# First loads in the order of the first batch's needs, second values made three steps later, statistics paced anew, and experts' gates spread from 128 rows

## The chip, the cores and the metric

The kernel runs on all 8 cores of one Trainium2 chip. Each core gets the whole input, rolled so that its own four of the 32 batches come first; it computes the first attention for all 32 batches and the later layers for its own four (the quantised layer also runs over all batches, for the maxima that its scales need). No core waits for another. The metric is the device time in microseconds (us) of the slowest core. Each core has TensorE (PE; its weight loads are listed as PEld), VectorE (DVE), ScalarE (ACT), GpSimd (POOL) and SyncE (SP, which only issues transfers); 16 DMA engines carry the transfers of all queues (q1 is SP's, q10 is ACT's, q0 is POOL's).

## The reference, cut to what matters

```
x = x + L0_xattn(layernorm(x), ctx)      # 32 batches x 128 tokens x 128, 16 heads of 8, no mask
x = x + L0_ffn(layernorm(x))             # 8-bit fake quantisation, scales from global maxima
x = x + L1_xattn(layernorm(x), ctx)      # the same attention, masked
x = x + L1_ffn(layernorm(x))             # 16 experts + 1 shared
   logits = x @ gate_w.T ; sel = top4(logits + expert_bias) ; g = softmax(logits[sel]) scattered to 16 columns
   out = swiglu_shared(x) + sum_e g[:, e] * swiglu_e(x)
```

## The kernel before, in words

**Layout.** A chunk is 4 batches (512 tokens). For each chunk c, four pieces of TensorE work make the operands of the first attention: K (keys, from the context), V (values, from the context), XT (the normalised input turned) and Q (queries from XT). `PIECES` (line 214) gives each piece a step; `at_step` groups them; `order` numbers them. Steps run from -12 to 37 (line 229 on); in step s each engine does its share for several batches in flight: scores of batch s, exponentials of batch s-3, and so on. Every engine has its own instruction list in this order, and semaphores tie the lists together.

**One step of the first layer.** TensorE makes the scores of batch s in two halves (line 550), and after each half VectorE takes row maxima (line 869, written M(s,0) and M(s,1) in what follows). From step 3 on both halves use the same two banks, so scores and maxima alternate. The maxima are turned on TensorE (line 581), negated on ScalarE, and sent by a 4 KB DMA (line 757) into the operand `QDW` of the transposed scores (line 569), which follow three steps later. ScalarE takes the exponentials (line 744), TensorE multiplies with the values (line 596).

**Pieces.** TensorE does a piece at the end of its step (line 515 XT, 519 K, 522 V, 526 Q). From the fifth piece on, a piece waits until ScalarE has kept all earlier pieces (`kept`) and VectorE has made the low halves of all earlier K and Q pieces (`low`); they share bank 5, except V of chunk 1, which has bank 6. Chunk 0 is made in steps -9 to -6 (K, V, XT, Q), chunk 1 in steps 0 (K and V), 1 (XT) and 2 (Q), chunk 2 in steps 3 to 6, and so on.

**Statistics.** VectorE takes mean and variance of one batch with line 827 and line 831. `stats_step` (line 230) sets the step of each batch: batches 0 to 7 in steps -12 to -5, then two a step in steps 0 to 2, then one a step, 11 steps ahead of the batch's own step. GpSimd normalises a whole chunk at once (lines 416 to 424) as soon as its four batches have statistics; chunk 0 alone is normalised on VectorE (line 899).

**First loads.** SP issues X chunk 0, context chunk 0, X chunk 1, context chunk 1. ScalarE's queue issues one load of `packed` (all eight weight matrices of both layers, an identity and ten columns; 128 rows of 4,648 B), then `bor`, two clips and an identity, then a function table load, one Exp, and in step -12 the zeroing of `QDW` (line 791). X chunks 2, 3 and 4 go out on ScalarE's queue in steps -9, -7 and -5, X chunks 5, 6 and 7 on SP's in steps 3, 5 and 9. GpSimd loads the experts' weights, 1 MB at a time, in steps 6, 14 and 22. While the loads run, TensorE does matmuls of ones on ones (`warm`, line 1033): 26 at the start, 3 at a time in steps 0 to 2, each one two passes in the profile.

**The experts.** In the last stage TensorE's list runs over 17 experts: for each, three passes of gate and three of up products (line 1497), and later three of the down product. For each of the 16 routed experts one matmul (line 1548) spreads the expert's row of gates over all partitions: the weights are `SEL[0:SPREAD_ROWS, j, :]`, the moving operand `GT[0:SPREAD_ROWS, :]`, with 32 rows. VectorE multiplies with the result (line 1673), ScalarE casts (line 1607), GpSimd makes the low part (line 1491), and the down product comes three experts later.

Of the kernel before, what the change touches and what calls it, by code (L numbers as in the profile page):

```python
# [78 lines left out]
def build(nc, x, ctxT, w, consts, outT):  # L79
    ds = bass.ds  # L80
    with ExitStack() as top:
# [117 lines left out]
        WEIGHTS_FROM = B - 1  # L199
        LEAD = 11  # L200
        WARM_START, WARM_FILL, WARM_FFN, WARM_DOWN, WARM_L1, WARM_MOE = 26, 3, 5, 7, 9, 5
        WARM_AFTER_DOWN, WARM_STEP, WARM_TAIL, WARM_HEAD = 11, 1, 2, 2

        def layer(L):
# [9 lines left out]
            if first:  # L214

                PIECES = [(4 * c + p - (5 if c else 9), c, p) for c in range(chunks) for p in range(4)]
                PIECES += [(4 * chunks + p - 5, chunks, p) for p in (K_PIECE, V_PIECE)]
            else:
                PIECES = []
            order = {(c, p): n for n, (_, c, p) in enumerate(PIECES)}  # L220
            at_step = {}
            for step, c, p in PIECES:

                at_step.setdefault(0 if first and step == -1 else step, []).append((c, p))
            LOWS = [(c, p) for _, c, p in PIECES if p in (K_PIECE, Q_PIECE)]
# [5 lines left out]
            for b in range(nb if first else 0):  # L231
                stats_step.setdefault(b - 12 if b < 2 * CB else max(b - LEAD, (b - 2 * CB) // 2), []).append(b)
            LAST = nb + TL + 3

            X_BY_ACT, X_BY_SP = (-9, -7, -5), (3, 5, 9)

# [11 lines left out]
            def piece_bank(c, p):  # L248

                if first and (c, p) == (1, V_PIECE):  # L250
                    return bank[6]
                return bank[(0, 1, 6, 5)[p]] if first and c == 0 else bank[5]
# [7 lines left out]
            with ExitStack() as own:  # L260
# [56 lines left out]
                with nc.Block() as block:  # L317
# [181 lines left out]
                    def _(pe):  # L499
                        def piece(c, p):  # L500
                            n = order[c, p]
                            u = q_slot(c)
                            out = piece_bank(c, p)
                            if not first or n >= 4 and (c, p) != (1, V_PIECE):

                                wait(pe, kept, n)
                                wait(pe, low, sum(order[cp] < n for cp in LOWS))
                            if first and (c, p) == (1, V_PIECE):

                                pe.wait_ge(kept, order[0, XT_PIECE] + 1)  # L510
# [61 lines left out]
                        def turn_maxima(b):  # L572
# [4 lines left out]
                            if first and b == 0:  # L577
                                pe.wait_ge(kept, order[1, V_PIECE] + 1)
                            if first and b == 0:
# [46 lines left out]
                        def turn_biases():  # L626

                            pe.wait_ge(made, 1)
                            for l in range(2):
                                nc.tensor.matmul(bank[7][:, l * D:(l + 1) * D], BVW[:, l, :], WO[:, l, :], start=True, stop=False)  # L630
                                ins = nc.tensor.matmul(bank[7][:, l * D:(l + 1) * D], onesf[0:1, :], bor[:, l, :],
                                                       start=False, stop=True)
                            ins.then_inc(biases_mm, 1)
# [17 lines left out]
                        for s in range(START, LAST):  # L651
# [30 lines left out]
                            for c, p in at_step.get(s, []):  # L682
                                piece(c, p)
                            if first and s == LAST - 1:

# [16 lines left out]
                    def _(act):  # L702
# [67 lines left out]
                        if first:  # L770
                            for dst, src in packed_loads:
                                act.dma_start(dst, src).then_inc(packed_in, 16)
                            for dst, src in clip_loads:
                                act.dma_start(dst, src).then_inc(clips_in, 16)
                            act.wait_ge(const_made, 1)

                            nc.scalar.activation(SIG[:, 0:1], onesf[:, 0:1], ACT.Exp)
                        else:
                            for n, half in enumerate(HALVES):
# [6 lines left out]
                        for s in range(START, LAST):  # L786
                            t_, o = s - TL, s - TL - 1
                            if first and s in X_BY_ACT:
                                load_x(act, 2 + X_BY_ACT.index(s))
                            if first and s == START:  # L790
                                nc.scalar.activation(QDW[:, 0, :], onesf[:, 0:1].to_broadcast([P, NG * HG * CT // 2]),
                                                     ACT.Copy, scale=0.0).then_inc(zeroed[0], 1)
                            if alive(t_):
# [199 lines left out]
        sd_diag = sb("sd_diag", [P, D])  # L993
        packed_in, ffn_in, clips_in = (sem(f"{n}_loaded") for n in ("packed", "ffn_weights", "clips"))
        x_in = [sem(f"x_loaded{n}") for n in range(NC)]
        zeroed = [sem(f"operands_zeroed{u}") for u in range(2)]
# [5 lines left out]
        sd_made, w_turned = sem("down_scales_made"), sem("weights_turned")  # L1002
        packed_loads = [(packed[:, :], consts["packed"]), (bor[:, :, :], w["bo"])]
        later_loads = [(packedb[:, P:], consts["packedb"][:, P:]), (GW[:, :], w["gate_w"]),
# [424 lines left out]
        def moe():  # L1429
# [10 lines left out]
            SLOTS = 4  # L1440
            SPREAD_ROWS = 2 * E
            BY_DVE = (EN - 2, EN - 1)
# [5 lines left out]
            with ExitStack() as own:  # L1448
# [44 lines left out]
                with nc.Block() as block:  # L1493
                    @block.tensor
                    def _(pe):
# [44 lines left out]
                        def spread_gates(j):  # L1540
                            if j == 0:
                                pe.wait_ge(g_kept, 1)
                                if SPREAD_ROWS > 2 * E:
                                    pe.wait_ge(padded_gates, 1)
                            if j >= 2:
# [90 lines left out]
                    def _(pool):  # L1636
                        part_power(pool, FINAL, final_root)
                        nc.gpsimd.tensor_copy(identh[:, :], identf).then_inc(ident_made, 1)
                        if SPREAD_ROWS > 2 * E:
                            pool.wait_ge(ident_made, 1)  # L1640
                            nc.gpsimd.memset(GT[2 * E:, :], 0.0).then_inc(padded_gates, 1)
                        for j in by_pool:
# [152 lines left out]
```

## Time and profile before

| | |
|---|---|
| time, median of 3 runs | 310.42 us (308.33, 310.42, 310.84) |
| the profiled execution | 311.11 us |
| span of its slowest core (core 4) | 309.3 us |
| spans of cores 0 to 7 | 305.4, 302.7, 300.9, 304.2, 309.3, 304.5, 300.6, 307.2 us |
| PE, DVE, ACT, POOL busy on core 4 | 89%, 76%, 62%, 47% of the span |
| granted TensorE clock, mean of core 4 | 0.938 of 2.4 GHz |

The time of an execution is that of the slowest core and some 1.8 us around its span. The stages of core 4 are: loads and operands of the first chunk, 0 to 18.8 us; first attention, to about 160 us; the quantised layer, to about 225 us; second attention, to about 262 us; experts, to 309.3 us. The profile gives the granted clock as a share of full speed: 1.00 is 2.4 GHz, 0.50 is 1.2 GHz.

### The profile page before, as it was taken

How to read it: one execution, taken by the hardware profiler on the slowest of the kernel's cores; microseconds unless marked ns; L12 is line 12 of the kernel's file. 1: busy time of each engine (PE TensorE's matmuls, PEld its weight loads, DVE VectorE, ACT ScalarE, POOL GpSimd, SP SyncE). 2: the span in 40 equal slices, each digit the busy share in tenths (PEclk: the TensorE clock that was granted, in tenths of full speed). 3: DMA queues.
4: the chain of work that ended last, by engine and by line, in shares of the span. 5: the costliest groups of instructions: out<-in, count | busy, mean ns of one | idle time of the engine just before them, and what ended most of it. 6: DMA issues, size and time to landing. Idle time of an engine off the chain costs nothing. (4 is left out here: it accounts for less than half of the span.)

```text
span 309.3 us, 6939 instructions; the slowest of 8 cores (300.6 to 309.3 us)
## 1 busy us (share of the span) xinstructions
PE 275.7 (89%) x2407; PEld 167.7 (54%) x2412; DVE 234.7 (76%) x567; ACT 192.0 (62%) x401; POOL 145.9 (47%) x201
## 2 busy tenths in 40 slices
PE   8699899989999999999989848664789798999995
PEld 8467265756667576666656634221763267643332
DVE  0766779989999999999997953999659325777563
ACT  4415777877778787787777247996120673446543
POOL 8169504418779695879563112644420002007761
PEclk9958799999999999999998875999599999999999
DMA  6663563666343644337320000000003000000000
GB/s 157 179 169 98 145 174 92 171 221 190 99 129 115 195 145 125 97 89 241 94 54 3 1 3 0 1 0 0 2 0 104 3 0 2 1 2 0 0 3 34
DMA packets 24565, 24.27 MB, mean 78 GB/s; under 512 B 3809, under 2 KB 22562, under 8 KB 24146
## 3 DMA queue, kind: packets, MB, share of 16 engines
q1 hardware_dynamic: 20544, 18.65, 21.4%
q0 software_dynamic: 528, 3.34, 3.3%
q10 hardware_dynamic: 3458, 1.83, 2.4%
q8 instruction: 20, 0.33, 0.5%
q14 instruction: 15, 0.12, 0.1%
HBM read 16.33 MB, written 7.34 MB: 77 GB/s over the span
## 5 line engine op out<-in xcount | busy, mean ns | idle before, releaser
L869 DVE TENSOR_REDUCE M<-PS 128x8 bf16<-128x1024 f32 x72 | 87.2, 1215 | 10.8 <-PE PS L550 10.2
L744 ACT ACTIVATE PT<-PS 128x512 f32<-128x512 f32 x144 | 82.5, 600 | 12.1 <-PE PS L569 10.6
L569 PE MATMUL PS<-QDW,KPB 97*128 97x512 f16 x144 | 55.3, 394 | 1.1 <-DMA QDW<-MT 0.8
L596 PE MATMUL PS<-PT,VR 128*25 128x128 f32 x1152 | 40.0, 280 | 0.0
L1033 PE MATMUL PS<-onesf 128*128 128x128 f32 x196 | 33.0, 323 | 2.0 <-DVE onesf L1021 1.1
L1033 PEld LDWEIGHTS PS<-onesf 128*128 128x128 f32 x196 | 29.2, 229 | 5.2 <-issue 3.3
L596 PEld LDWEIGHTS PS<-PT,VR 128*25 128x25 f32 x1152 | 30.3, 105 | 2.6 <-issue 2.0
L550 PE MATMUL PS<-KD,HL 32*128 32x512 f16 x144 | 29.2, 394 | 1.5 <-DVE M L869 1.5
L1491 POOL TENSOR_TENSOR HLE<-HE,HH 128x512 f16<-128x512 f32 x15 | 17.3, 1155 | 23.2 <-ACT HH L1607 23.0
L416 POOL TENSOR_TENSOR NWT<-MV,CONST 128x4 f32<-128x4 f32 x14 | 2.8, 198 | 52.0 <-DVE KD L848 35.4
L569 PEld LDWEIGHTS PS<-QDW,KPB 97*128 97x128 f16 x144 | 13.5, 98 | 20.3 <-issue 16.7
L763 ACT COPY OT<-PS 128x256 f32<-128x256 f32 x36 | 13.4, 372 | 16.7 <-PE PS L596 16.7
L857 DVE RECIPROCAL REC<-PS 128x16 f32<-128x16 f32 x36 | 9.1, 252 | 17.1 <-PE PS L608 16.5
L608 PEld LDWEIGHTS PS<-packed,OT 128*128 128x128 f32 x144 | 19.5, 195 | 3.5 <-ACT OT L763 0.8
L608 PE MATMUL PS<-packed,OT 128*128 128x72 f32 x144 | 21.0, 268 | 0.2 <-ACT OT L763 0.2
L720 ACT ACTIVATE HL<-PS,packed 128x512 f16<-128x512 f32 x17 | 11.7, 687 | 13.3 <-PE PS L519 9.5
L1408 ACT ACTIVATE SL<-PS,SWX 128x512 f32<-128x512 f32 (+1 forms) x24 | 16.6, 751 | 0.3 <-PE PS L1360 0.2
L1597 ACT ACTIVATE SLE<-PS 128x512 f32<-128x512 f32 x17 | 10.1, 597 | 8.8 <-PE PS L1497 8.7
L154 POOL TENSOR_TENSOR RSTD<-VAR,CONST 128x3 f32<-128x3 f32 (+1 forms) x2 | 1.4, 708 | 29.7 <-DVE VAR L149 28.7
L1673 DVE TENSOR_TENSOR HE<-HU,PS 128x512 f32<-128x512 f32 x16 | 11.0, 685 | 5.9 <-PE PS L1548 5.9
L550 PEld LDWEIGHTS PS<-KD,HL 32*128 32x128 f16 x144 | 6.9, 91 | 15.5 <-issue 6.8
L1607 ACT CAST HH<-HE 128x512 f16<-128x512 f32 x16 | 9.8, 614 | 8.7 <-DVE HE L1673 8.6
(223 smaller groups left out, 602.8 us busy)
## 6 DMA issues: line engine op xcount, KB each, us to landing
k_scratch<-HL SPq DMA_DIRECT2D x27, 128.0 KB, 2.7
q_scratch<-HL SPq DMA_DIRECT2D x27, 128.0 KB, 2.7
KPB<-k_scratch SPq DMA_DIRECT2D x9, 384.0 KB
QDW<-q_scratch SPq DMA_DIRECT2D x36, 96.0 KB
w_raw<-in_w POOLq DMA_DIRECT2D x3, 1024.0 KB, 6.2
CX<-in_ctxT SPq DMA_DIRECT2D x9, 256.0 KB, 4.1
X<-in_x SPq DMA_DIRECT2D x5, 256.0 KB, 5.7
X<-in_x ACTq DMA_DIRECT2D x3, 256.0 KB, 3.6
```

The lines of the kernel that those rows point to most:

```text
L550: ins = nc.tensor.matmul(bank[at + k], HL[rows, u, q_hi, tok], KD[rows, u, :, tok], start=first, stop=True, tile_position=(rows.start, 0))
L569: nc.tensor.matmul(bank[2 + g % 2], KP[u][0:MROW + 1, g, tok], QD[u][0:MROW + 1, g, :, tok], start=first, stop=True).then_inc(st_mm, 1)
L596: ins = nc.tensor.matmul(bank[4][32 * c:32 * c + VS, half * S:(half + 1) * S], values[:, start:start + VS], PT[:, b % 2, n // HG, n % HG * ...
L608: ins = nc.tensor.matmul(bank[6][:, half * NP * VW:(half + 1) * NP * VW], OT[:, b % 2, half * S:(half + 1) * S], used_rows, start=True, st ...
L720: ins = nc.scalar.activation(HL[:, u, part, :], src, ACT.Identity, bias=bqk[:, weights, bias:bias + 1])
L744: nc.scalar.activation(PT[:, b % 2, g, :], bank[2 + g % 2], ACT.Exp, scale=SCALE).then_inc(exped, 1)
L763: nc.scalar.copy(OT[:, b % 2, :], bank[4][:, 0:2 * S]).then_inc(ot_kept, 1)
L869: nc.vector.tensor_reduce(M[:, b % 2, 2 * HG * half:2 * HG * (half + 1)], PS[:, at:at + 1024].rearrange("p (h t) -> p h t", t=S), AX.X, AL ...
L1033: nc.tensor.matmul(at, onesf[:, :], onesf[:, :], start=True, stop=True)
L1408: nc.scalar.activation(SL[0:rows, m % RING, :], bank[m % 2][0:rows, :], ACT.Silu, scale=SWX[0:rows, i:i + 1]).then_inc(silu, 1)
L1491: return engine.tensor_tensor(HL[:, j % SLOTS, :], hidden(j), HH[:, j % SLOTS, :], ALU.subtract)
L1673: nc.vector.tensor_tensor(HE[:, j % SLOTS, :], HU[:, j % RING, :], gbanks[j % 2][:, :], ALU.mult).then_inc(hid, 1)
```

## The change

It has four parts, and no part changes what is computed.

- **Loads.** `packed` is loaded in two sets. The first, on ScalarE's queue as before: identity and first query weights (1 KB a row), first key and value weights (two pieces of 512 B a row), the ten columns (40 B a row). Then come the Exp and the zeroing of `QDW`, and only behind them in the list the second set: the second layer's matrices (three pieces of 512 B a row), both output matrices (1 KB a row), `bor`, and after it the clips and the identity. TensorE's bias products wait for a new semaphore of the second set. X chunk 4 goes to SP's queue; SP's X loads come in steps 2, 6, 10 and 14.
- **Pieces.** Chunk 1: K in step 0, XT in 1, Q in 2, V in 3 (ahead of K of chunk 2, and in bank 5 like the others).
- **Statistics.** Batches 4 to 7 one step later (steps -7 to -4), batches 8 to 11 in steps 0 to 3, the rest nine steps ahead of their own step instead of eleven. `warm` runs 20 at the start instead of 26, and 5 after V and 5 after XT of chunk 0.
- **Gates.** `SPREAD_ROWS` goes from 32 to 128. GpSimd zeroes the added 96 rows of `GT` in two memsets ahead of the experts' loop; `SEL` holds zeros there already.

```diff
-        LEAD = 11
-        WARM_START, ... = 26, ...
+        LEAD = 9
+        WARM_PIECE = 5
+        WARM_START, ... = 20, ...
-                PIECES = [(4 * c + p - (5 if c else 9), c, p) for c in range(chunks) for p in range(4)]
+                PIECES = [(p - 9, 0, p) for p in range(4)]
+                PIECES += [(step, 1, p) for step, p in enumerate((K_PIECE, XT_PIECE, Q_PIECE, V_PIECE))]
+                PIECES += [(4 * c + p - 5, c, p) for c in range(2, chunks) for p in range(4)]
-                stats_step.setdefault(b - 12 if b < 2 * CB else max(b - LEAD, (b - 2 * CB) // 2), []).append(b)
+                stats_step.setdefault(b - 12 if b < CB else b - 11 if b < 2 * CB else b - 8 if b < 3 * CB else b - LEAD, []).append(b)
-            X_BY_ACT, X_BY_SP = (-9, -7, -5), (3, 5, 9)
+            X_BY_ACT, X_BY_SP = (-9, -7), (2, 6, 10, 14)
-                if first and (c, p) == (1, V_PIECE):
-                    return bank[6]
-                            if not first or n >= 4 and (c, p) != (1, V_PIECE):
+                            if not first or n >= 4:
                                 wait(pe, kept, n)
                                 wait(pe, low, sum(order[cp] < n for cp in LOWS))
                         def turn_biases():
                             pe.wait_ge(made, 1)
+                            pe.wait_ge(rest_in, 16 * len(rest_loads))
+                            if first and s in (-8, -7):
+                                warm(WARM_PIECE)
                             for dst, src in packed_loads:
                                 act.dma_start(dst, src).then_inc(packed_in, 16)
+                            act.wait_ge(const_made, 1)
+                            nc.scalar.activation(SIG[:, 0:1], onesf[:, 0:1], ACT.Exp)
+                            nc.scalar.activation(QDW[:, 0, :], ..., ACT.Copy, scale=0.0).then_inc(zeroed[0], 1)
+                            for dst, src in rest_loads:
+                                act.dma_start(dst, src).then_inc(rest_in, 16)
                             for dst, src in clip_loads:
                                 act.dma_start(dst, src).then_inc(clips_in, 16)
-        packed_loads = [(packed[:, :], consts["packed"]), (bor[:, :, :], w["bo"])]
+        def packed_parts(first_column, matrices, layer):
+            return [part[:, first_column:first_column + 2 * D * matrices].rearrange("p (n l d) -> p n l d", n=matrices, l=2)
+                    [:, :, layer, :] for part in (packed, consts["packed"])]
+        packed_loads = [(packed[:, 0:P + D], consts["packed"][:, 0:P + D]), packed_parts(P + 2 * D, 2, 0),
+                        (columns, consts["packed"][:, P + 8 * D:])]
+        rest_loads = [packed_parts(P, 3, 1), (packed[:, P + 6 * D:P + 8 * D], consts["packed"][:, P + 6 * D:P + 8 * D]),
+                      (bor[:, :, :], w["bo"])]
-            SPREAD_ROWS = 2 * E
+            SPREAD_ROWS = P
-                            nc.gpsimd.memset(GT[2 * E:, :], 0.0).then_inc(padded_gates, 1)
+                            nc.gpsimd.memset(GT[2 * E:4 * E, :], 0.0).then_inc(padded_gates, 1)
+                            nc.gpsimd.memset(GT[4 * E:, :], 0.0).then_inc(padded_gates, 1)
```

## Rows read from the trace of the kernel before

**Rows 1.** Spans and mean granted TensorE clock, by core.
```profile
core 4: 309.3 us, clock 0.938
core 5: 304.5 us, clock 0.965
```

**Rows 2.** Core 4 by stretches: length, busy time by engine (PE, PEld, DVE, ACT, POOL), clock, DMA.
```profile
14.00:25.00 11.00, 10.76 (x33) 6.95 (x34) 6.42 (x20) 2.00 (x5) 6.47 (x11) 0.54 0.55 152
...
40.00:160.00 120.00, 118.18 (x1408) 77.16 (x1406) 112.61 (x262) 94.46 (x217) 77.78 (x123) 1.00 0.48 141
...
262.00:309.30 47.30, 44.13 (x205) 18.53 (x205) 29.98 (x73) 23.87 (x43) 18.00 (x17) 0.99 0.02 7
```

**Rows 3.** Timeline of core 4, 0 to 36 us: start, length, instruction, idle before.
```profile
1.13 7.70 PE L1033 MATMUL PS<-onesf 128*128 128x128 f32 x52 [1.13 <-DVE onesf L1021]
...
7.91 0.29 DVE L827 BATCH_NORM_STATS2 STATS<-X 128x6 f32<-128x128 f32 x1 [6.45 <-DMA X<-in_x]
...
12.88 0.66 PE L515 MATMUL PS<-packed,XN 128*128 128x128 f32 x4 [1.86 <-DVE XN L899]
...
18.79 1.23 DVE L869 TENSOR_REDUCE M<-PS 128x8 bf16<-128x1024 f32 x1 [1.14 <-PE PS L550]
...
25.95 1.22 DVE L869 TENSOR_REDUCE M<-PS 128x8 bf16<-128x1024 f32 x1 [3.57 <-PE PS L550]
```

**Rows 4.** Timeline of VectorE on core 5, 0 to 22 us.
```profile
6.90 0.29 DVE L827 BATCH_NORM_STATS2 STATS<-X 128x6 f32<-128x128 f32 x1 [5.44 <-DMA X<-in_x]
...
16.37 1.19 DVE L869 TENSOR_REDUCE M<-PS 128x8 bf16<-128x1024 f32 x1
17.48 0.48 DVE L827 BATCH_NORM_STATS2 STATS<-X 128x6 f32<-128x128 f32 x2
...
20.50 1.23 DVE L869 TENSOR_REDUCE M<-PS 128x8 bf16<-128x1024 f32 x1 [1.27 <-PE PS L550]
```

**Rows 5.** DMA queues of core 4, 0 to 5 us: packets, MB, share of 16 engines.
```profile
q10 hardware_dynamic: 105, 0.49, 46.4%
q1 hardware_dynamic: 62, 0.03, 4.8%
```

**Rows 6.** The same, 5 to 7 us.
```profile
q1 hardware_dynamic: 514, 0.37, 59.7%
```

**Rows 7.** Timeline of TensorE on core 1, 16 to 36 us.
```profile
19.83 1.05 PE L522 MATMUL PS<-packed,CX 128*128 128x128 f32 x8
20.81 0.39 PE L550 MATMUL PS<-KD,HL 32*128 32x512 f16 x2
...
29.26 0.39 PE L550 MATMUL PS<-KD,HL 32*128 32x512 f16 x2 [0.70 <-DVE M L869]
...
29.96 1.10 PE L519 MATMUL PS<-CX,packed 128*128 128x512 f32 x2
```

**Rows 8.** Timeline of ScalarE on core 1, 27 to 36 us.
```profile
35.31 0.62 ACT L728 COPY VR<-PS 128x512 f32<-128x512 f32 x1 [0.29 <-PE PS L522]
```

**Rows 9.** Timeline of core 5, 50 to 61 us.
```profile
50.99 0.51 ACTq L757 DMA_DIRECT2D QDW<-MT  x1
...
55.57 0.83 SPq L238 DMA_DIRECT2D X<-in_x  x1
...
59.67 0.38 PE L569 MATMUL PS<-QDW,KPB 97*128 97x512 f16 x1 [2.83 <-DMA QDW<-MT]
```

**Rows 10.** Core 5 by stretches, columns as in rows 2.
```profile
56.00:58.00 2.00, 0.83 (x8) 0.46 (x6) 1.86 (x6) 1.25 (x3) 0.00 (x0) 1.00 1.01 322
```

**Rows 11.** Timeline of core 4 in the experts' loop, 299.7 to 301.5 us.
```profile
299.75 0.38 PE L1497 MATMUL PS<-HH,experts_lo 128*128 128x512 f16 x1
...
300.06 0.39 PE L1548 MATMUL PS<-GT,SEL 32*128 32x512 f16 x1
...
300.38 0.39 PE L1497 MATMUL PS<-HH,experts_hi 128*128 128x512 f16 x1
...
300.60 0.38 PE L1497 MATMUL PS<-HLE,experts_hi 128*128 128x512 f16 x1
```

More of the change, by code:

```diff
@@ L199, in build @@
         WEIGHTS_FROM = B - 1
-        LEAD = 11
-        WARM_START, WARM_FILL, WARM_FFN, WARM_DOWN, WARM_L1, WARM_MOE = 26, 3, 5, 7, 9, 5
+        LEAD = 9
+        WARM_PIECE = 5
+        WARM_START, WARM_FILL, WARM_FFN, WARM_DOWN, WARM_L1, WARM_MOE = 20, 3, 5, 7, 9, 5
         WARM_AFTER_DOWN, WARM_STEP, WARM_TAIL, WARM_HEAD = 11, 1, 2, 2
@@ L222, in layer @@
             for step, c, p in PIECES:
-                at_step.setdefault(0 if first and step == -1 else step, []).append((c, p))
+                at_step.setdefault(step, []).append((c, p))
             LOWS = [(c, p) for _, c, p in PIECES if p in (K_PIECE, Q_PIECE)]
@@ L503, in piece @@
                             out = piece_bank(c, p)
-                            if not first or n >= 4 and (c, p) != (1, V_PIECE):
+                            if not first or n >= 4:
                                 wait(pe, kept, n)
                                 wait(pe, low, sum(order[cp] < n for cp in LOWS))
-                            if first and (c, p) == (1, V_PIECE):
-                                pe.wait_ge(kept, order[0, XT_PIECE] + 1)
                             if p == XT_PIECE:
@@ L577, in turn_maxima @@
                             if first and b == 0:
-                                pe.wait_ge(kept, order[1, V_PIECE] + 1)
+                                pe.wait_ge(kept, order[0, XT_PIECE] + 1)
                             if first and b == 0:
@@ L772, in _ @@
                                 act.dma_start(dst, src).then_inc(packed_in, 16)
+                            act.wait_ge(const_made, 1)
+                            nc.scalar.activation(SIG[:, 0:1], onesf[:, 0:1], ACT.Exp)
+                            nc.scalar.activation(QDW[:, 0, :], onesf[:, 0:1].to_broadcast([P, NG * HG * CT // 2]),
+                                                 ACT.Copy, scale=0.0).then_inc(zeroed[0], 1)
+                            for dst, src in rest_loads:
+                                act.dma_start(dst, src).then_inc(rest_in, 16)
                             for dst, src in clip_loads:
                                 act.dma_start(dst, src).then_inc(clips_in, 16)
-                            act.wait_ge(const_made, 1)
-                            nc.scalar.activation(SIG[:, 0:1], onesf[:, 0:1], ACT.Exp)
                         else:
@@ L789, in _ @@
                                 load_x(act, 2 + X_BY_ACT.index(s))
-                            if first and s == START:
-                                nc.scalar.activation(QDW[:, 0, :], onesf[:, 0:1].to_broadcast([P, NG * HG * CT // 2]),
-                                                     ACT.Copy, scale=0.0).then_inc(zeroed[0], 1)
                             if alive(t_):
@@ L994, in build @@
         packed_in, ffn_in, clips_in = (sem(f"{n}_loaded") for n in ("packed", "ffn_weights", "clips"))
+        rest_in = sem("other_weights_loaded")
         x_in = [sem(f"x_loaded{n}") for n in range(NC)]
@@ L1543, in spread_gates @@
                                 if SPREAD_ROWS > 2 * E:
-                                    pe.wait_ge(padded_gates, 1)
+                                    pe.wait_ge(padded_gates, 2)
                             if j >= 2:
```

## The prediction

> **What bounds the kernel.** I read the spans by core first, then the granted clock by stretches, then timelines where the cores differ. The metric is the slowest core, and the cores differ by what their TensorE clock did early: core 4 ends at 309.3 us, core 5 at 304.5 [rows 1]. Core 4 ran from 14 to 25 us at a mean of 0.54, that is mostly at 1.2 of 2.4 GHz [rows 2]; before it, its TensorE had stood idle for 1.86 us ahead of the turn of the first chunk [rows 3]. From first statistics to M(0,0), and from there to M(1,0), core 4 takes 18.79 - 7.91 = 10.88 and 25.95 - 18.79 = 7.16 us [rows 3], core 5 takes 16.37 - 6.90 = 9.47 and 20.50 - 16.37 = 4.13 us [rows 4]. So the fall of the clock costs core 4 (10.88 - 9.47) + (7.16 - 4.13) = 4.4 us, nearly the whole gap between the two.
>
> From 40 to 160 us VectorE is busy 112.61 of 120 us and TensorE 118.18 [rows 2]: a step has little slack on either, so what the start gains mostly stays gained, and work put into these steps mostly costs its length. In the experts' stage TensorE is busy 44.13 of 47.30 us and bounds it [rows 2].
>
> **Loads.** VectorE on core 4 waits for X chunk 0 until 7.91 us [rows 3]. In the first 5 us q10 moved 0.49 MB in 105 packets and q1 only 0.03 MB in 62 [rows 5]: the queues take turns by packet, and a row of `packed` is nine times as long as a row of X. What is needed first now is 256 KB of X and 261 KB of `packed` in rows of 1 KB and less, together 0.53 MB; 0.52 MB had moved by 5.0 us, so at the same pace both are through at 5.1. Before, q1 stood at 0.03 MB at 5.0 and moved 0.37 in the next 2 us [rows 6], so X's 0.26 MB were through at about 6.25 and seen 1.66 later. The same lag gives 6.7; the rows being shorter and less uneven, I take 6.6 on every core: **-1.3 us** on core 4, **-0.3** on core 5. Bounds: 5.1 (no lag at all) and 7.9 (no gain). ScalarE's later issues, the second set and TensorE's new wait for it lie beside this: the second set's 0.33 MB, sharing with as much of q1 at the 0.185 MB/us of rows 6, end at 5.1 + 3.6 and are seen by about 10.4; the bias products come behind Q, and the turn ahead of Q came at 12.88 [rows 3]. If that cover goes, TensorE stands idle by the overhang.
>
> The second `warm` of 5 stands between XT and Q. Ten passes at 7.70 / 52 = 0.148 us [rows 3] are 1.48 us, of which ScalarE's copy of XT covers some 0.7 (0.62 for a copy of that size [rows 8] and about 0.1 of handing over): **+0.8 us** on every core (bounds 0 and 1.5). The first lies in the idle 1.86 us and costs nothing; should XN come earlier than it ends, it costs what it overhangs. Both fill the idle time after which the clock fell, and I take it that the fall does not come: **-4.4 us** on core 4 (bounds 0 and 4.4), nothing on core 5.
>
> **Pieces and statistics.** V of chunk 1 leaves step 0. On core 1 it begins at 19.83 and the next scores at 20.81 [rows 7]; without it they come 1.0 us earlier, and VectorE's idle 1.27 us before M(1,0) [rows 4] shows that it follows: -1.0. One batch of statistics less in steps 1 and 2 (0.24 us for a bn_stats by the 0.48 of two [rows 4], and half of that again for the aggregate) is -0.7, the second batch in step 3 gives back 0.2. In step 3 V now stands ahead of K of chunk 2, and both use bank 5: K waits until ScalarE has kept V. That is 1.05 us of V [rows 7], 0.62 of copy [rows 8] and some 0.1 of handing over, +1.8 ahead of the next scores, as K, at 29.96 [rows 7], already waits for the low half of Q. Early steps together: +0.3. The two batches of statistics taken out of the first steps come back in steps 21 and 22, where VectorE has no room: 2 x 0.36 = +0.7 (bounds 0 and 0.7). Sum **+1.0** on every core (bounds -1.0, if V fills idle time in step 3, and +2.5). GpSimd starts chunk 2 at step 3 instead of step 1; its result is due in step 5, covered by two steps of some 4 us [rows 4]; if that cover goes, it costs the overhang.
>
> **X chunk 7 leaves step 9.** There core 5 waits 2.83 us for the 4 KB row sent at 50.99, with X chunk 7 issued at 55.57 into the full queues [rows 9]. 256 KB less at 322 GB/s [rows 10] is **-0.8 us** on cores that wait there (bounds 0 and -2.8); in step 10 SP issues its X load only behind the wait of that step.
>
> **Gates.** Passes with 128 rows follow each other at 300.60 - 300.38 = 0.22 us; into the 32-row pass it is 0.31 and out of it 0.32 [rows 11]. A pass of 128 rows among others should cost 0.22 on both sides: 0.10 + 0.09 less for each. The first two of the 16 stand side by side, so 15 pairs: **-2.9 us**, on every core, as TensorE bounds the stage. GpSimd's two memsets lie ahead of the loop, where it waits for the first expert anyway. Bounds 0 and -2.9.
>
> The Trainium skill's page "TensorE: Matmul & The Clock Gate" speaks against this part: its section "LDWEIGHTS (loading the stationary operand)" says that a 32-row weight load takes as long as a 128-row one, and its closing table that a single matmul of 32 rows takes as long as one of 128. By that alone the term is 0. The spacing in rows 11 differs although the passes last 0.38 and 0.39 us, and "TensorEngine Tiling (Array Packing)", section "Key Properties", has changing the tiling mode drain the engine, which agrees with it.
>
> **Sum.** Core 4: 309.3 - 1.3 + 0.8 - 4.4 + 1.0 - 0.8 - 2.9 = 301.7. Core 5: 304.5 - 0.3 + 0.8 + 1.0 - 0.8 - 2.9 = 302.3, which then ends last. The execution of the rows took 311.11 us for a span of 309.3; 302.3 is 7.0 less, 304.1. It lies 0.7 above the median of 310.42; against that median the prediction is **303.4 us**.
>
> **Rivals.**
> *The clock still falls on a core at the start.* The turn still waits for VectorE; eight cores have eight phases. For it: two fills of 1.48 us may not meet the idle time. Against: on core 5 nothing fell. Core 4 ends at 306.1, the time is 303.4 + 3.8 = 307.2, say 307.4 with some loss elsewhere. Chance 0.16.
> *The gates gain nothing* (the rule above, or another wait takes the place: VectorE's product or GpSimd's low part). For it, the equal lengths; against, the spacing, and that TensorE idles only 3.2 us of the stage [rows 2]. 303.4 + 2.9 = 306.3. Chance 0.08.
> *The change of loads does not do what it says*: both sets are on one queue, and with more and shorter rows X comes no earlier, while the fill stays. Core 5 gives 302.6 and core 4 303.0 instead of 302.3: 304.1. For it: three more issues on ScalarE's queue at 0.51 us each [rows 9]. Chance 0.10.
> *Slower: step 3 lets the clock fall.* V, its copy and K in one bank leave TensorE idle about 0.7 us in a step where it already idles 0.70 us [rows 7]. If it then runs at 1.2 GHz through steps 3 to 5, some 11 us as in rows 2, and again where it waits behind, its near-full load doubles: up to 11 us for both. 303.4 + 11 = 314.4. It decides by whether every core's clock from 25 to 45 us reads near 0.5. Chance 0.05.
>
> **How the numbers follow.** The forecast has the remaining 0.61. A difference under about 1% (3.1 us) can't be told from no change here. Faster by more than that means under 307.3: forecast, loads and gates rivals, and under half of the first rival, 0.61 + 0.10 + 0.08 + 0.06 = 0.85. Within 1%: the rest of the first rival, 0.10. Slower: 0.05. The range: below, loads without a lag (-1.5 on core 5), the fill (-0.8) and the early steps (-2.0) at their low ends give 299.1, and as not all three come together I stop at 300.0; above, the first rival with a little more, 307.8.
>
> **What would show it.** On every core the clock reads 1.00 from 14 to 25 us and first statistics come by 6.6 us. M(1,0) follows M(0,0) by about 3.1 us. In step 3 V and K stand with a gap of some 0.7 us between them. Passes of line 1548 stand 0.22 us from both neighbours, and the experts' stage is 2.9 us shorter. The prediction fails if a clock of 0.5 shows up in a new place on any core, if the wait for the 4 KB row stays or grows, or if VectorE or GpSimd ends the experts' waits.

## The result, and the profile after

The changed kernel took **306.21 us** (median of 4 runs, 305.80 to 306.38) beside 310.63 for the kernel before: a ratio of 0.9886, 95% interval 0.9839 to 0.9932. The direction and the range held; the size did not: 4.4 us came by the medians and 3.5 by the ratio, where 7.0 were forecast. The profiled execution took 306.22 us. Times and means here and below leave out the executions in which one die ran longer at a lower clock. Spans and clocks by core, columns as in [rows 1]:

```profile
core 1: 304.4 us, clock 0.961
...
core 3: 299.0 us, clock 0.959
...
core 6: 304.1 us, clock 0.955
core 7: 298.4 us, clock 0.977
```

The slowest and the best core lie 6.0 us apart. The metric is the slowest of eight cores, so the question is what core 1 meets and core 3 doesn't. The stretches of both (length, TensorE busy, granted clock, DMA share, GB/s), core 1 first:

```profile
14.00:25.00 11.00, 10.67 (x65) 6.46 (x65) 9.85 (x18) 4.62 (x10) 8.65 (x11) 1.00 0.63 168
25.00:40.00 15.00, 13.55 (x122) 7.20 (x122) 10.34 (x19) 10.41 (x23) 7.70 (x12) 0.89 0.55 142
...
55.00:72.00 17.00, 14.69 (x168) 9.14 (x160) 12.66 (x34) 10.72 (x26) 5.18 (x11) 0.90 0.67 181
```

```profile
14.00:25.00 11.00, 10.67 (x64) 6.45 (x63) 9.92 (x18) 4.62 (x10) 8.58 (x11) 1.00 0.58 142
25.00:40.00 15.00, 13.20 (x128) 7.82 (x126) 11.14 (x21) 11.26 (x24) 7.77 (x12) 1.00 0.60 153
...
55.00:72.00 17.00, 15.91 (x173) 10.32 (x172) 15.38 (x39) 12.77 (x30) 8.27 (x18) 1.00 0.67 190
```

From 14 to 25 us both clocks read 1.00, as on all eight cores, where core 4 read 0.54 in [rows 2]. But core 1 has two dips of the clock that core 3 lacks, in 25 to 40 and in 55 to 72 us, and in the second stretch its engines do less work: VectorE is busy 12.66 us instead of 15.38. The kernel before has dips in both stretches too: from 31.0, 35.3 and 36.3 us on cores 0, 4 and 7, and near 61 us on cores 0, 3 and 5.

The first dip falls in step 3. TensorE on core 1 (start, length, instruction, idle before and its releaser):

```profile
27.14 1.13 PE L520 MATMUL PS<-packed,CX 128*128 128x128 f32 x8
28.98 1.86 PE L517 MATMUL PS<-CX,packed 128*128 128x512 f32 x2 [0.71 <-ACT VR L729]
30.62 0.63 PE L567 MATMUL PS<-QDW,KPB 97*128 97x512 f16 x1
```

K of chunk 2 (L517) waits 0.71 us for ScalarE's copy of V out of the shared bank, as on every core. On core 1 it then runs at half clock, 1.86 us instead of 1.12 on core 3; the same happens on core 6, and on no other.

The second dip comes with the wait for the 4 KB maxima row. Core 1 from 50 to 60 us, with the issues of the DMA queues:

```profile
50.94 0.77 POOL L463 DMA_DIRECT2D w_raw<-in_w  x1
...
51.76 0.51 ACTq L758 DMA_DIRECT2D QDW<-MT  x1
51.81 2.44 SPq L368 DMA_DIRECT2D QDW<-q_scratch  x4
...
54.29 1.82 SPq L340 DMA_DIRECT2D k_scratch<-HL  x3
...
56.90 0.74 SPq L326 DMA_DIRECT2D CX<-in_ctxT  x1
...
59.84 0.51 PE L567 MATMUL PS<-QDW,KPB 97*128 97x512 f16 x1 [2.23 <-DMA QDW<-MT]
```

The row goes out at 51.76 and is seen 8.1 us later. X chunk 7, which [rows 9] show in these steps, is gone; the wait is not. GpSimd's 1 MB load of expert weights left 0.8 us ahead of the row. The queues of core 1 from 50 to 61 us (packets, MB, share of 16 engines) show that load as the largest single thing in them, q1 being SP's transfers and q10 ScalarE's row:

```profile
q0 software_dynamic: 176, 1.11, 39.0%
q1 hardware_dynamic: 1099, 1.08, 36.6%
...
q10 hardware_dynamic: 62, 0.01, 0.5%
```

When the row moves is seen in shorter stretches. These are all the lines of the same view from 51.76 to 55.76 us, the first 4 us behind the row's issue, and from 99.2 to 103.9 us, behind the row that follows the second 1 MB load:

```profile
q0 software_dynamic: 114, 0.92, 85.1%
...
q0 software_dynamic: 126, 1.01, 75.0%
```

In both only GpSimd's queue moves, and not one packet of q10. The row's packets go out with the last of the load's. The two rows land 7.9 and 7.3 us after their issue, where the 240 rows of this trace that leave away from these loads take 2.4 us in the median.

Core 1 waits twice more for a row, 0.8 us at 106.7 and 1.5 at 143.3, each some 8 us after GpSimd's second and third load (98.4 and 134.5). On every core a row leaves 0.7 to 0.8 us behind each of these two loads and lands late, after 5.1 to 7.9 us. TensorE waits only for what exceeds some 6.5 us, which happens on cores 1, 5 and 7. Over the layer these waits are 4.5 us on core 1 and 5.4 on core 5; on core 3 there is one of 1.0.

The experts' stage did what was forecast. TensorE on core 1, with nothing of [rows 11]'s wider steps left around the spreading pass (L1559):

```profile
290.92 0.38 PE L1508 MATMUL PS<-HH,experts_lo 128*128 128x512 f16 x1
291.14 0.38 PE L1559 MATMUL PS<-GT,SEL 128*128 128x512 f16 x1
291.35 0.38 PE L1508 MATMUL PS<-XHR,experts_hi 128*128 128x512 f16 x1
```

From the first to the last spreading pass it is 21.37 us on every core, 24.27 before.

### The profile page after: what moved, and what is told of

The parts are those of the page before. It is cut to its first block and busy times, and to the rows that moved or that the text cites. A ratio compares the mean times of both kernels' runs of the same rounds, so it can differ in the third digit from the quotient of the medians.

```text
span 304.4 us, 6969 instructions; the slowest of 8 cores (298.4 to 304.4 us)
## 1 busy us (share of the span) xinstructions
PE 268.6 (88%) x2420; PEld 164.8 (54%) x2420; DVE 235.4 (77%) x567; ACT 191.9 (63%) x401; POOL 147.1 (48%) x203
## 2 busy tenths in 40 slices
DMA packets 25525, 24.27 MB, mean 80 GB/s; under 512 B 4001, under 2 KB 23650, under 8 KB 25106
## 5 line engine op out<-in xcount | busy, mean ns | idle before, releaser
L1371 PE MATMUL PS<-XQ,WGT 128*128 128x512 bf16 (+1 forms) x24 | 10.3, 428 | 6.8 <-ACT SL L1419 3.6
L621 PE MATMUL PS<-packed,OF 128*128 128x128 f32 x72 | 14.8, 287 | 0.4 <-ACT OF L769 0.4
L418 POOL TENSOR_TENSOR NWT<-NWT,CONST 128x4 f32<-128x4 f32 x14 | 14.3, 1022 | 1.1
```

Source lines behind the costliest of these rows:

```text
L418: link(nc.gpsimd.tensor_tensor(r, v, CONST[:, 1, :], ALU.pow))
L621: nc.tensor.matmul(bank[7][:, S:S + D], OF[:, b % 2, :], WO[:, L, :], start=True, stop=True).then_inc(proj, 1)
```

## The experiments

Beside the time of the slowest core I use the mean of the eight spans, as dips fall on other cores in each run while that mean varies by about 1 us between runs of one kernel. It was 301.4 us for the changed kernel (301.0 to 302.0 in its four runs) and 303.7 to 304.1 for the kernel before. The intervals of the ratios of two variants often overlap; where I tell two variants apart, I go by this mean and by the traces.

**Where V of chunk 1 stands**

```diff
-  (0, K_PIECE), (1, XT_PIECE), (2, Q_PIECE), (3, V_PIECE)
+  (0, K_PIECE), (0, V_PIECE), (1, XT_PIECE), (2, Q_PIECE)   # V in bank 6, with the waits of before
```

> The changed kernel with V of chunk 1 back in step 0 and in bank 6; all other parts of the change stay. Theory (V, its copy and K of chunk 2 stand one behind the other in bank 5 in step 3, and TensorE's idle time there lets the clock fall on some cores): M(3,1) to M(4,0) comes back from 3.45 to about 1.8 us on every core, no core shows a granted clock under 0.9 between 26 and 38 us, M(0,0) to M(1,0) goes back from 3.03 to 4.1 us; net 0.6 us less on a core whose clock never fell and some 2 us less on one whose clock fell there, 305 us. Rival (V costs the same in either step, and the falls between 26 and 38 us have nothing to do with it): 306.2 us with falls still there. Second rival (V in step 0 lets the clock fall at 14 to 25 us as in the kernel before, warm passes or not): 308 to 310 us.

304.06 us, ratio to the kernel before 0.9809 (0.9749 to 0.9870); mean over cores 299.6. M(3,1) to M(4,0) is 1.76 us on average (3.77 in the changed kernel), M(0,0) to M(1,0) 3.93, and no clock is under 0.9 from 26 to 38 us on any core. The theory holds, and the mean falls by 1.8 us. From M(0,0) to M(4,0) it is 14.31 us instead of 15.70. From M(10,0) to M(12,0) it is 11.22 instead of 11.81, but that stretch lies anywhere from 10.70 to 12.37 in the ten kernels that leave the 1 MB load where it was, so this part is not V's for certain. V in step 0 does not bring the early fall back.

```diff
+  if first and (c, p) == (1, V_PIECE): return bank[7]     # still in step 3
-  wait(pe, kept, n)
+  wait(pe, kept, n - 1 if first and (c, p) == (2, K_PIECE) else n)
+  turn_normed(0): pe.wait_ge(kept, order[1, V_PIECE] + 1)
```

> The changed kernel with V of chunk 1 still in step 3, but in bank 7, so that K of chunk 2 does not wait for ScalarE's copy of V. Theory (it is the shared bank that costs): M(3,1) to M(4,0) goes from 3.45 to about 2.7 us (the copy of 0.62 and the handing over are gone, V's own 1.05 us stays), no fall of the clock between 26 and 38 us, about 0.7 us less on every core and 2 us less where the clock fell: 305 us. Rival (V's own work in a step that has no room for it costs, not the bank): M(3,1) to M(4,0) stays at 3.4 us and the falls stay, 306.2 us.

305.61 us, 0.9862 (0.9804 to 0.9920); mean 299.8. M(3,1) to M(4,0) is 2.47 us on cores that wait for nothing else, 3.45 with the shared bank, and no clock dips there. TensorE of core 1, first with V in bank 7, then with V in step 0:

```profile
27.12 1.13 PE L522 MATMUL PS<-packed,CX 128*128 128x128 f32 x8
28.08 1.02 PE L519 MATMUL PS<-CX,packed 128*128 128x512 f32 x2
```

```profile
28.53 0.39 PE L552 MATMUL PS<-KD,HL 32*128 32x512 f16 x2 [0.70 <-DVE M L875]
...
29.23 1.10 PE L521 MATMUL PS<-CX,packed 128*128 128x512 f32 x2
```

Without the shared bank K follows V at once. So of the 1.7 us that step 3 got longer, 1.0 is the shared bank and 0.7 V's own work. The clock dips between 26 and 40 us on 12 of 48 cores with V in step 3 and bank 5 (the changed kernel and five kernels below), on 0 of 8 with bank 7, and on 0 of 24 with V in step 0 (v_step0, w_late4, cols_first). Eight cores are few: at 12 in 48, and if cores fell independently, none of eight would dip about one time in ten. With the old pieces and the old pace of the statistics 7 of 16 cores dip (the kernel before and loads_only), and best1 further down, with V in step 0, has two dips at a wait for the context. So V behind the other pieces of step 3 goes with some of these dips and is not the only cause; that the clock falls there by the shared bank, and not by V's work in that step, is likely by the gap of 0.71 us and not shown. The medians of v_step0 and v_bank7 differ by 1.5 us, their means by 0.2: the slowest core of v_bank7 waited 1.6 us for a row past 95 us and dipped at 105.

**The gates**

```diff
-            SPREAD_ROWS = P
+            SPREAD_ROWS = 2 * E
```

> The changed kernel with the gates spread from 32 rows again; the zeroed rows are still written. Theory (a 32-row pass between 128-row passes costs about 0.1 us on each side): from the first to the last spreading pass 24.28 us instead of 21.37, every core 2.9 us longer, 309.1 us. Rival (the gates' term is zero and the shorter stage had another cause): 21.4 us from first to last, 306.2 us.

309.9 us, 0.9996 (0.9957 to 1.0034); mean 304.6. First to last spreading pass 24.27 us. TensorE on core 0:

```profile
291.96 0.38 PE L1508 MATMUL PS<-HH,experts_lo 128*128 128x512 f16 x1
292.27 0.39 PE L1559 MATMUL PS<-GT,SEL 32*128 32x512 f16 x1
292.59 0.39 PE L1508 MATMUL PS<-XHR,experts_hi 128*128 128x512 f16 x1
```

0.31 and 0.32 us around a pass of 32 rows, 0.22 and 0.21 around one of 128. Everything else in the change together, then, gained nothing that can be told in the slowest core: this kernel has all of it but the gates and takes as long as the one before. As the loads alone gain some 2 us (loads_only, below), the other parts gave that back.

**The wait for the maxima row**

```diff
-  if s == 8 * n + 4 * half + 10: split_weights(n, half)
-  if s == 6 + 8 * n: load_weights(n)
+  if s == 8 * n + 4 * half + 12: split_weights(n, half)
+  if s == 8 + 8 * n: load_weights(n)
```

> The changed kernel with GpSimd's three 1 MB loads of expert weights and their splits two steps later each; no other transfer is moved. Theory (the 4 KB maxima row waits because the 1 MB load stands in the queues together with SP's loads of steps 8 and 9): the waits of line 567 for the row at 55 to 62 us fall from 1.0 to 5.4 us a core to under 0.5, no clock under 0.9 between 56 and 68 us, M(10,0) to M(12,0) comes to about 9 us from a mean of 11.8; a smaller wait may show 9 us later, where the 1 MB now stands; the time falls by 2 to 3 us to about 303.5 us. Rival (SP's q loads, CX, WDR and WR alone hold the row back): the waits at 55 to 62 us stay, 306.2 us. Second rival (the 1 MB alone does it, wherever it stands): waits of the same size 9 us later, 306.2 us.

306.0 us, 0.9896 (0.9854 to 0.9937); mean 301.5. The waits at 56 to 62 us stayed, 0.9 to 3.1 us a core. This one tells nothing: the first load still left at 49.7 to 52.0 us, because GpSimd runs ahead of the steps and issues it right behind its adds of step 6, wherever it stands up to the normalising of step 10. Four steps, with V back in step 0:

```diff
+  if s == 8 * n + 4 * half + 14: split_weights(n, half)
+  if s == 10 + 8 * n: load_weights(n)
```

> The changed kernel with V of chunk 1 in step 0 and bank 6 (304.06 us with that alone), and GpSimd's three 1 MB loads and their splits four steps later. Two steps did not move the first load (it was issued at 50 to 52 us, as it waits for nothing and only follows GpSimd's adds of step 6); four put it behind the normalising of step 10, at about 65 to 70 us. Theory (the 1 MB load beside SP's loads of steps 8 and 9 holds the 4 KB row): the waits at 55 to 62 us fall from a mean of 1.6 us to under 0.5, no clock under 0.9 from 56 to 68 us, M(10,0) to M(12,0) is about 9 us on every core; 302 us, or 303 if some of it comes back at 66 to 75 us. Rival (SP's 1.07 MB of steps 8 and 9 hold it alone): waits of 1.6 us at 55 to 62 us as now, 304.1 us.

304.06 us, 0.9775 (0.9718 to 0.9832); mean 299.4. M(10,0) to M(12,0) is 9.12 to 9.16 us on every core (11.22 on average with V in step 0 alone), with no wait and no dip at 55 to 62 us. But the wait came back with the load; core 5:

```profile
70.83 0.77 POOL L465 DMA_DIRECT2D w_raw<-in_w  x1
...
71.21 0.53 ACTq L762 DMA_DIRECT2D QDW<-MT  x1
...
81.04 0.59 PE L571 MATMUL PS<-QDW,KPB 97*128 97x512 f16 x1 [3.81 <-DMA QDW<-MT]
```

Four cores waited 1.0 to 3.8 us at 78 to 81 us. So the 1 MB load makes the row late, and SP's loads of steps 8 and 9 alone do not. It is not the only thing that holds a row: five cores wait 0.3 to 0.9 us for one at 30 to 31 us, some 40 us ahead of the first 1 MB load, and nothing here explains that. The next one moves the first load alone to about 35 us, in the changed kernel with nothing else touched:

```diff
-  if s == 6 + 8 * n:
+  if s == (6 + 8 * n if n else 5):
+      if n == 0: pool.wait_ge(s_mm, 10)
       load_weights(n)
```

> The changed kernel with GpSimd's first 1 MB load alone moved: it now waits for the scores of step 4 and leaves at about 36 us, where the queues carry some 50 GB/s, instead of 50 to 53 us; the second and third stay at about 97 and 133 us. Theory (a 4 KB row that is issued while the 1 MB load is under way comes late, wherever the load stands, and the more the more SP has in the queues): no wait for the row over 0.4 us at 55 to 63 us and no clock under 0.9 from 56 to 68 us on any core, small waits at 40 to 46 us at most, waits at 103 to 107 and 142 us on one to three cores as now; the mean over cores falls from 301.4 by about 2.5, the slowest core from 306.2 to about 304 us. Rival (SP's loads hold the row back too): half of the waits stay at 55 to 63 us, 305.3 us. Second rival (the load moves the wait to 40 to 46 us at full size): 306.2 us.

303.83 us, 0.9807 (0.9757 to 0.9856); mean 299.2. Core 1:

```profile
33.41 0.51 ACTq L760 DMA_DIRECT2D QDW<-MT  x1
...
34.80 0.77 POOL L463 DMA_DIRECT2D w_raw<-in_w  x1
...
37.62 0.53 ACTq L760 DMA_DIRECT2D QDW<-MT  x1
```

No core waits for the row from 52 to 64 us, M(10,0) to M(12,0) is 9.13 us on all, and no clock dips there; from 30 to 52 us one core waits 0.2 us. As on core 1, on six of the eight cores one row leaves 1.4 us ahead of the load and the next 2.8 us behind it. That next row still takes 4.2 to 5.7 us to land, but TensorE does not need it sooner. The late waits at 103 to 105 and 139 us stay on four cores. The load was worth 2.2 us of the mean and 2.4 of the slowest core.

```diff
-            X_BY_ACT, X_BY_SP = (-9, -7), (2, 6, 10, 14)
+            X_BY_ACT, X_BY_SP = (-9, -7, -5), (3, 5, 9)
```

> The changed kernel with X loaded at the old steps: chunks 2 to 4 by ScalarE, chunks 5 to 7 by SP at steps 3, 5 and 9. Theory (the wait for the 4 KB maxima row at 56 to 62 us is the time in which all that stands in the queues drains, and X chunk 7 at step 9 adds 256 KB to some 2.1 MB): the waits of line 567 there grow from a mean of 2.0 us a core to about 2.8, and the time from 306.2 to about 307 us. Rival (X chunk 7 stands behind the row and has no part in it): a mean of 2.0 us as before, 306.2 us. Second rival (the new places, chunk 5 at step 6 above all, made the wait longer): the mean falls to 1.3 us, as in the kernel before, and the time to 305.5 us.

306.6 us, 0.9857 (0.9785 to 0.9929); mean 301.4, the same as with the new places. The waits at 56 to 62 us average 1.5 us (2.0), with single cores from 0.7 to 2.8 (1.0 to 3.0). X's places make no difference that this can tell.

**The start**

```diff
-        WARM_PIECE = 5
+        WARM_PIECE = 0
```

> The changed kernel without the two sets of 5 warming passes behind the first chunk's V and turn; the opening 20 stay. Theory (these passes keep the clock up where TensorE waits for the normalised chunk and for ScalarE): one to four of the eight cores show a granted clock of about 0.5 between 14 and 25 us, those end 4 us later, 309 us; on the others the turn and Q come 0.2 us (second set) to 0.9 us (first set, where K and V end late) sooner. Rival (with loads that come earlier the idle time is too short for a fall, and the passes only cost): no fall at 14 to 25 us on any core, and 305.5 us.

304.9 us, 0.9801 (0.9733 to 0.9869); mean 300.2. The rival holds: the clock reads 1.00 from 14 to 27 us on all eight cores without these passes, and the turn of chunk 0 comes at 10.38 us on average instead of 11.03, M(0,0) at 15.08 instead of 15.85. Core 5:

```profile
8.29 1.05 PE L520 MATMUL PS<-packed,CX 128*128 128x128 f32 x8
10.42 0.66 PE L513 MATMUL PS<-packed,XN 128*128 128x128 f32 x4 [1.08 <-DVE XN L901]
11.75 1.12 PE L524 MATMUL PS<-XNT,packed 128*128 128x512 f32 x2 [0.68 <-ACT XNT L710]
```

An idle 1.08 us ahead of the turn lets the clock stand here. In the kernel before, cores 0, 1 and 3 stood idle 1.4 to 1.7 us at that place and kept the clock; core 4 with the 1.86 us of [rows 3] and core 7 with 2.17 us lost it.

> The kernel before with one part of the change alone: the first loads split and in the new order, the zeroing ahead of the second set; no warming passes between the pieces, opening passes 26, pieces, statistics, X and gates as before. Theory (the earlier loads alone shorten TensorE's idle time ahead of the first turn so far that the clock no longer falls there): first statistics by 6.2 us on every core, no clock under 0.9 from 14 to 27 us, and as the cores that fell set the time, 310.6 falls by 3 to 4 to about 307 us. Rival (the warming passes are what kept the clock up): falls at 14 to 27 us on one to three cores, 309.5 us.

Its edit is the diff of `packed_loads`, `rest_loads`, the zeroing and the wait in `turn_biases`, put into the kernel before. 307.7 us, 0.9941 (0.9905 to 0.9976); mean 302.9. First statistics by 5.7 us, and no dip from 14 to 27 us on any core. The loads alone end the early fall: here and in the three other kernels without the passes (no_warm_piece above, best1 and best2 below) none of 32 cores has it, where two of eight had it in the kernel before. The time falls by 1.8 us by the ratio, about half of what the theory expected. They do not keep the clock up after it: four cores dip between 28 and 36 us.

```diff
-        packed_loads = [first part, second part, columns]
+        packed_loads = [columns, first part, second part]    # V in step 0
```

> The changed kernel with V of chunk 1 in step 0 and bank 6, and ScalarE's first three loads in another order: the 5 KB of columns ahead of the two loads of weights. Theory (K waits for the smallest load because it stands last of three, 5 to 8 us from issue to landing): K begins by 8.0 us on every core (it was 7.1 to 9.7), the turn of chunk 0 by 11.0 (10.3 to 12.7), about 1 us less on the late cores: 303.3 us. Rival (the queues share the same bytes, and whichever load stands last comes as late): K at 7.1 to 9.7 us as now, 304.1 us.

304.86 us, 0.9806 (0.9743 to 0.9868); mean 299.6, as without it. K begins at 7.2 to 9.4 us: the rival holds, the last load comes as late, whichever it is.

**Put together**

With the edits of v_step0 and no_warm_piece:

```diff
-  if s == 8 * n + 4 * half + 10: split_weights(n, half)
-  if s == 6 + 8 * n:
+  if s == 8 * n + 4 * half + (14 if n else 10): split_weights(n, half)
+  if s == (10 + 8 * n if n else 5):
+      if n == 0: pool.wait_ge(s_mm, 10)
       load_weights(n)
```

> The changed kernel with V of chunk 1 in step 0 and bank 6, without the warming passes between the pieces, with the first 1 MB load at about 35 us and the second and third, with their splits, four steps later. Theory (the gains seen apart add up: 1.8 us of the mean over cores by V, 1.2 by the passes, 2.0 to 2.5 by the load): the mean over cores goes from 301.4 to about 296, the best core to 294.5, the slowest to 299 or 300 us of span, a time of about 301 us. Rival (the slowest core is set by whichever wait is left, here those at 118 to 121 us): mean as above, but slowest 303 us.

302.43 us, 0.9775 (0.9711 to 0.9839); mean 299.0. Less than the sum. The late waits are gone on all cores, but every core waits for the row or for CX before 50 us, 1.0 to 4.0 us in all. TensorE on core 0, 20 to 50 us:

```profile
PE PS L523 <- DMA CX<-in_ctxT: 2.0, 1, 2.0
PE PS L573 <- DMA QDW<-MT: 2.0, 1, 2.0
```

With V in step 0 and no warming passes the steps come sooner and the load does not (35.1 to 36.9 us). On six of eight cores a row now leaves 0.0 to 1.2 us behind it and lands after 5.4 to 8.0 us; in w_early it left 1.4 us ahead. On core 0 that row goes out at 35.93 and is seen at 43.54. The waits of 0.2 to 1.0 us for a row at 30 to 32 us, on cores 1, 5, 6 and 7, come ahead of the load.

```diff
-          pool.wait_ge(s_mm, 10)
+          pool.wait_ge(s_mm, 13)
-  if first and c >= 2 and s == 4 * c - 7: load_ctx(c)
+  if first and c >= 2 and s == (4 * c - 7 if c > 2 else -1): load_ctx(c)
```

> The kernel of best1 with two places mended that its trace shows: the first 1 MB load waits for the first scores of step 6 (about 38 us, behind SP's loads of steps 4 and 5, in place of 35), and CX for chunk 2 is loaded by SP two steps sooner, as K of chunk 2 waited 2.0 us for it on cores 0 and 4. Theory (those two waits and the falls of the clock behind them are what best1 still loses at 28 to 49 us): no wait for the row over 0.3 us at 40 to 50 us, none for CX at 26 to 30 us, no clock under 0.9 before 150 us on any core; the mean over cores goes from 299.0 to about 296.5, the slowest core from 302.4 to about 299 us. Rival (the row waits for the 1 MB load wherever it stands, now at 46 to 50 us): 302.4 us.

**300.27 us** (299.85 to 300.76), 0.9678 (0.9628 to 0.9729). The theory holds in the main: no clock is under 0.9 from 14 to 150 us, and CX costs nothing at 26 to 30 us. But the row still costs 0.8 us on core 1 at 47 us, over the 0.3 us expected, and 0.4 us on core 4 at 31 us, and core 7 waits 1.2 us for CX at 46 us. The cores end together:

```profile
core 0: 297.8 us, clock 0.958
...
core 2: 297.0 us, clock 0.971
...
core 5: 298.0 us, clock 0.960
```

The mean is 297.7, 1.2 above what was expected. The waits to be saved were read from the profiled execution of best1, whose own mean of 300.2 lies 1.2 above that of all four; against that execution the gain is the 2.4 us. Both kernels lose in the quantised layer: from the end of M(31,1) to the first spreading pass it is 117.5 us in best1, 117.4 in best2 and 115.3 in the changed kernel. The clock from 163 to 190 us reads 0.68 on core 0 of best2 (0.87 in the changed kernel). Why it stands lower there was not tried.

## Why the prediction was right and wrong

Terms, as means over the eight cores of the profiled executions unless said otherwise. First where the time went: M(0,0) comes 1.7 us sooner than in the kernel before (15.85 after 17.56), but M(31,1) 0.1 us later (154.96 after 154.84). What the start gained was lost again inside the first attention, 1.1 us of it in these two executions from M(10,0) to M(12,0). Of the 3.4 us by which the mean span of these two executions fell, 2.9 are the gates.

- **Loads, and the early fall (-1.3 or -0.3, and -4.4): the fall ended, but not by the cause that I gave.** First statistics came at 5.21 us (7.67), by 6.0 on every core where 6.6 was taken, so the loads were sized too small. The fall is gone on the cores like core 4. But I gave its end to the warming passes; loads_only and no_warm_piece show that the loads do it alone.
- **Warming passes (+0.8): the size came out near by luck.** M(0,0) comes 0.8 us sooner without them. Of this, 0.2 us are the second set, which was to cost all of it: Q minus the turn went from 1.33 to 1.55. Some 0.4 are the first set, which was to cost nothing, through the overhang that the text named only as a condition: where nothing stands between, the turn follows the first XN by 1.17 us, but on core 2 of the changed kernel XN starts at 9.08 and the turn comes at 11.10, behind a late K and V and the passes. The last 0.2 is no cost of theirs, as XN itself began sooner in that execution (9.15 instead of 9.38).
- **Pieces and statistics (+0.3, and +0.7 later).** V out of step 0 and its place in step 3 were sized well: M(0,0) to M(1,0) 3.03 instead of the 4.13 of [rows 4], and 3.45 instead of 1.76 from M(3,1) to M(4,0), +1.7 for a forecast of +1.8. The statistics term was not: M(1,0) to M(3,1) is 8.89 where 8.73 stood, a loss of 0.2 for a forecast gain of 0.5. With V in step 0 (v_step0) M(0,0) to M(3,1) is 12.55 us, and 12.72 in loads_only, which has the old pace; that leaves 0.2 for the new pace. The later cost of 0.7 is 0.13 on the cores that wait for nothing.
- **X chunk 7 leaves step 9 (-0.8): this step failed.** It rested on [rows 9] and [rows 10], which show X chunk 7 issued while the row is on its way, and took the nearest transfer for the cause. No gain came: M(10,0) to M(12,0) is 11.81 after 10.70, both inside the 10.70 to 12.37 of the kernels with the load in its old place. The cause stood some 5 us earlier in the same trace: the 1 MB load of GpSimd, 0.8 to 0.9 us ahead of the row both before and after. The row's packets move only as that load ends, the wait moves with it, and without it the stretch takes 9.13 us; x_old shows that X has no part that can be told.
- **Gates (-2.9): right.** First to last spreading pass went from 24.27 to 21.37 us. A pass of 32 rows lasts 0.39 us and one of 128 rows 0.38; the price lies in the spacing around it, 0.31 and 0.32 us against 0.22 and 0.21. The Trainium skill's page "TensorE: Matmul & The Clock Gate", section "Why this matters for your kernels", has a single matmul of 32 rows take as long as one of 128; the passes here agree, the term of 0 weighed beside it does not. The Trainium skill's page "TensorEngine Tiling (Array Packing)", section "Key Properties", says that changing the tiling mode drains TensorE; the spacing agrees with it.

The sum failed a second time, in how it went from one core to the slowest. I took core 5 as the core that ends last and gave it the mean of each term. Core 1 of the changed kernel against that forecast of 302.3: 1.5 us less up to M(0,0), 1.6 more from there to M(4,0), of which about 1.2 is the dip of the clock in step 3, 0.6 more from M(10,0) to M(12,0), 1.7 more from there to M(31,1) by the later waits, and 0.3 less elsewhere: 304.4. The kernel has several places where one core or another loses 1 to 3 us, and the slowest of eight is the one that met the most of them. A last 0.7 us of the miss is the step from the execution of the rows to the median: the profiled execution of the changed kernel took 306.22 us, and the median is 306.21.

Of the rivals, the one on the slower side had the right place and too high a price: in step 3 the clock falls on cores 1 and 6 alone, which lose 1.2 and 1.4 us from M(3,1) to M(4,0), not on every core. Of the signs that the text had named for its own failure one came: the wait for the 4 KB row stayed. A clock of 0.5 in step 3 came too, but the kernel before had dips near there.

**What stays open.** Whether the new pace of the statistics ends the dips at 26 to 38 us that the old one has on 7 of 16 cores; no run had it alone. Why a 1 MB load holds the row for 5 us on one core and for 8 on another, which decides which cores wait at 106 and 143 us. And how much SP's transfers add: at the second and third load the row is late with the load alone in the queues, and behind the first, beside SP's, it takes 6.7 to 8.7 us.

## What to carry to other kernels

Where a wait ends on a small transfer, look for the largest transfer that was issued just ahead of it on any queue, not for the one beside it, and test it by moving that one alone; an engine that runs ahead of the written order needs a wait to move it. When the metric is the slowest of several cores, list the places where any core stalls, and forecast the worst core from their count, not from the mean of each. Two parts that are meant to cure one stall are worth trying one by one: here the passes cost some 0.6 us for a fall that the loads had ended.

## What was unexpected of the hardware

A 4 KB row on ScalarE's queue that leaves within 1 us of a 1 MB GpSimd load moves no packet until most of that load is through: in all 24 such cases of the changed kernel 0.9 to 1.1 MB of the 1.11 go ahead of the row's first packet, and the row lands after 5.1 to 8.7 us (9.7 on core 5 of w_late4) instead of 2.4. A row that leaves 2.8 us behind the load (w_early) lands after 4.2 to 5.7 us. And in best2, which leaves first attention 5.1 us sooner than the kernel before, the clock from 163 to 190 us stands at 0.68 to 0.81 (0.68 to 0.87 in the changed kernel), so that part of what was gained ahead of it is lost again.
